# First attention and first FFN put into one block, the FFN's first groups beside the attention's last batch and drain, masks ahead of the bulk of the rows

**Profiler page.** How to read it: one execution, slowest core, us unless ns; L and a number is a source line. 1 busy time by engine, 2 the same in 40 slices (tenths; PEclk the granted TensorE clock), 3 DMA queues, 4 the chain that set the end, 5 groups by cost and what they waited for, 6 DMA issues and landing times.

```text
span 1041.0 us, 21434 instructions
## 1 busy us (share of the span) xinstructions
PE 923.5 (89%) x6695; PEld 727.0 (70%) x6695; DVE 742.5 (71%) x2630; ACT 651.5 (63%) x1879; POOL 478.7 (46%) x716
## 2 busy tenths in 40 slices
PE   3689899899998836899989999979999999999998
PEld 3567777777776624688866666766777767669987
DVE  4599999999999826476532322377877778776785
ACT  2588899899988803422213433336677777787874
POOL 2267787877876645026800020337052111027994
PEclk9799999999999957999999999997999999999999
DMA  8988998998898109502213242437644354204550
GB/s 187 228 193 184 188 200 178 191 196 185 179 180 190 43 11 341 209 1 82 102 52 111 88 130 68 102 76 158 148 77 64 57 136 65 38 7 167 183 183 31
DMA packets 106110, 135.53 MB, mean 130 GB/s; under 512 B 10192, under 2 KB 79760, under 8 KB 105872
## 3 DMA queue, kind: packets, MB, share of 16 engines
q1 hardware_dynamic: 96768, 119.88, 49.4%
q0 software_dynamic: 3072, 8.39, 2.7%
q10 hardware_dynamic: 6160, 5.90, 1.6%
HBM read 79.87 MB, written 16.52 MB: 93 GB/s over the span
## 4 chain that ended last, share of the span: by engine, by line
PE 44%; POOL 5%; DVE 4%; issue 2%; ACT 1%; DMA 1%; DVEq 0%; POOLq 0%; ACTq 0%
PE r_up L1525 7%; PE r_up L836 7%; PE r_up L769 5%; PE r_up L1515 5%; PE r_spare L1468 4%; PE r_down L781 4%; PE r_down L852 3%; PE r_down L1538 3%; POOL p_own L1421 2%; POOL p_wide L1421 2%; PE r_up L1468 1%; DVE x L1005 1%; PE r_spare L828 1%; PE r_up L844 1%; PE r_spare L1475 1%
## 5 line engine op out<-in xcount | busy, mean ns | idle before, releaser
L412 ACT ACTIVATE d_Z<-d_Z,d_negmax 128x256 f32<-128x256 f32 x512 | 253.4, 498 | 46.7 <-DVE d_negmax L498 45.5
L498 DVE CUSTOM_DVE_ANT_0 d_Z<-d_scores,d_bias 128x256 f32<-128x256 f32 x512 | 191.1, 410 | 13.8 <-DMA d_bias<-in_mask_full 7.3
L240 POOL TENSOR_SCALAR d_second<-d_Z,d_coef,minus_lambda 128x256 f32<-128x256 f32 x256 | 142.7, 567 | 34.5 <-PE d_turned L327 23.4
L325 PE MATMUL d_turned<-ident,d_Z 128*128 128x128 f32 x512 | 129.6, 292 | 1.6 <-POOL d_second L240 1.6
L1720 ACT ACTIVATE p_Z<-p_Z,p_small 128x256 f32<-128x256 f32 x256 | 114.9, 500 | 18.6 <-DVE p_small L1883 17.7
L327 PE MATMUL d_turned<-ident,d_second 128*128 128x128 f32 x512 | 122.6, 278 | 0.0
L1883 DVE CUSTOM_DVE_ANT_0 p_Z<-r_up,p_bias 128x256 f32<-128x256 f32 x256 | 97.1, 418 | 11.7 <-PE r_up L1515 11.7
L315 PE MATMUL d_scores<-d_k_st,d_q_st 48*128 48x256 f32 x512 | 65.4, 335 | 42.4 <-DVE d_negmax L498 34.2
L412 ACT ACTIVATION_READ_ACCUMULATOR d_Z<-d_Z,d_negmax 128x1 f32 x512 | 96.8, 189 | 0.0
L769 PE MATMUL r_up<-r_xT,r_Wup 128*128 128x512 f32 x384 | 91.9, 395 | 5.3 <-POOL r_Wdown L685 5.3
L1525 PE MATMUL r_up<-ident,p_Z 128*128 128x128 f32 x512 | 85.3, 290 | 9.4 <-issue 7.7
(11 more groups left out here) (249 smaller groups left out, 2089.2 us busy)
## 6 DMA issues: line engine op xcount, KB each, us to landing
d_bias<-in_mask_full SPq DMA_DIRECT2D x64, 512.0 KB, 7.1
d_k_st<-d_k_src SPq DMA_DIRECT2D x96, 128.0 KB, 5.6
d_q_st<-d_q_src SPq DMA_DIRECT2D x96, 128.0 KB, 6.7
p_own_raw<-in_L_ffn_w SPq DMA_DIRECT2D x10, 1024.0 KB, 7.3
p_wide<-p_k_src SPq DMA_DIRECT2D x48, 128.0 KB, 4.2
p_wide<-p_q_src SPq DMA_DIRECT2D x48, 128.0 KB, 4.3
p_PT<-in_L_ffn_w SPq DMA_DIRECT2D x6, 1024.0 KB, 6.2
r_slots<-r_zeros SPq DMA_DIRECT2D x1, 4992.0 KB, 15.9
```

The lines of the kernel that those rows point to most:

```text
L240: last = nc.gpsimd.tensor_scalar(second[:, v % 2, q, :], Z[:, v % 4, 1, q, :], coef[:, v % 4, q:q + 1], mem["minus_lambda"][:, v % H:v % H ...
L325: nc.tensor.matmul(out, Z[:, u % 4, 0, q, k * P:(k + 1) * P], ident[:], is_transpose=True, start=True, stop=False)
L412: last = nc.scalar.activation(Z[:, u % 4, m, q, :], Z[:, u % 4, m, q, :], ACT.Exp, bias=negmax[:, u % 4, m, q:q + 1], scale=-1.0, accum_ou ...
L498: nc.vector.tensor_tensor_reduce(Z[:, u % 4, m, q, :], psS[u % 2][m][:, q * S:(q + 1) * S], bias[:, u % MASKS, q, :], -1.0, FLT_MAX, ALU.a ...
```

**Timings so far.**

- median of 3 runs: 1046.78 us
- the profiled execution's own time: 1042.71 us
- its span: 1041.0 us
- busy TensorE / VectorE / ScalarE / GpSimd: 923.5 / 742.5 / 651.5 / 478.7 us
- mean granted TensorE clock: 0.959

**Computes.**

```python
def _L0_xattn_ref(...):
    ...
    s1 = jnp.einsum('bhqd,bhkd->bhqk', q1, k1) * SCALE + attn_mask
    s2 = jnp.einsum('bhqd,bhkd->bhqk', q2, k2) * SCALE + attn_mask
    attn = jax.nn.softmax(s1, axis=-1) - lam * jax.nn.softmax(s2, axis=-1)
    out = jnp.einsum('bhqk,bhkd->bhqd', attn, v)
    rms = jnp.sqrt(jnp.mean(out * out, axis=-1, keepdims=True) + EPS)
    out = out / rms * rms_scale
    ...
    return out @ W_o

def _L0_ffn_ref(...):
    ...
    shared = jax.nn.silu(xf @ shared_w1.T) * (xf @ shared_w2.T) @ shared_w3.T
    scores = jax.nn.sigmoid(xf @ router_w.T)
    _, top_idx = jax.lax.top_k(scores + expert_bias, TOP_K)
    ...
    return (shared + routed).reshape(b, s, d)

x = x + jnp.tanh(g_xattn[0]) * _L0_xattn_ref(_layernorm(x, axis=-1), ctx_1024, ctx_1024, ...)
x = x + jnp.tanh(g_ffn[0]) * _L0_ffn_ref(_layernorm(x, axis=-1), ...)
x = x + jnp.tanh(g_xattn[1]) * _L1_xattn_ref(...)
x = x + jnp.tanh(g_ffn[1]) * _L1_ffn_ref(...)
```

**Change tried.** The two blocks become one program per engine. In the attention's loop each engine calls `beside(u)` at the end of turn u: FFN moments and normalised rows of groups 0 to 3 and the split of the first weights go into the last batch (turns 112 to 127), and turns 128 to 139 take `turn_x(0..5)`, `up(0..2)`, `down(0..1)`, ahead of and between batch 7's last steps. The FFN uses the attention's PSUM banks by name. LayerNorm lots are 4, 4, 6 and 2 tiles in place of 2, 2 and 12. At the start masks 4 and 6 go out ahead of the second half's stacks, x is loaded two tiles per batch, and the output weights are loaded and scaled in batch 1. The diff, without pure changes of indentation and cut to its core:

```diff
             load_mask(2)
-            sp.dma_start(raw_o[:], turn_w(A["L0_wo"])).then_inc(loaded["wo"], 16)
-            for dst, src in mem["rms_loads"]:
-                sp.dma_start(dst, src).then_inc(mem["rms_loaded"], 16)
             load_mask(4)
+        load_mask(6)
             stack("K", 0, 1)
             stack("Q", 0, 1)
-            sp.dma_start(X[:, 4:NT, :], xv[:, 4:NT, :]).then_inc(rest_x, 16)
...
-                if i % 2 == 0 and u + 6 < UNITS:
+            if i % 2 == 0 and 0 < u < UNITS - 6:
                     load_mask(u + 6)
+            if i == 4 and b + 2 < B:
+                sp.dma_start(X[:, 2 * b + 4:2 * b + 6, :], xv[:, 2 * b + 4:2 * b + 6, :]).then_inc(rest_x, 16)
+            if u == 8:
+                sp.dma_start(raw_o[:], turn_w(A["L0_wo"])).then_inc(loaded["wo"], 16)
...
-    LOTS = (slice(0, ST), slice(ST, 2 * ST), slice(2 * ST, NT))
+    LOTS = (slice(0, 4), slice(4, 8), slice(8, 14), slice(14, NT))
...
# SyncE
+            if u == UNITS - 16:
...
+                sp.wait_ge(over_with["ctx_split"], B)
         load(0)
...
# GpSimd
+            if u == UNITS - 13:
         root(0)
+            if u in (UNITS - 11, UNITS - 9, UNITS - 5):
+                pool.wait_ge(over_with["filled"], over_with["projected"])
+                split(0, [(UNITS - 11, UNITS - 9, UNITS - 5).index(u)])
...
# TensorE
+            if u == UNITS:
+                pe.wait_ge(over_with["shifted"], 4 * (UNITS - 1))
+                turn_x(0, x_bank[0])
+                turn_x(1, x_bank[1])
+            if u == UNITS + 1:
         pe.wait_ge(x_split, 2)
         pe.wait_ge(w_split, 1)
+                up(0, (0,))
+            if u == UNITS + 2:
+                pe.wait_ge(over_with["shifted"], 4 * UNITS)
+                up(0, (1,))
+            if u == UNITS + 3:
...
+            if u == UNITS + 4:
         pe.wait_ge(x_split, 4)
+                up(1, (0,))
+            if u == UNITS + 5:
+                up(1, (1,))
+            if u == UNITS + 6:
         down(0)
+            if u == UNITS + 7:
...
+            if u == UNITS + 8:
         pe.wait_ge(x_split, 6)
+                up(2, (0,))
+            if u == UNITS + 9:
+                up(2, (1,))
+            if u == UNITS + 11:
         down(1)
...
+        def rest():
+            turn_x(6, x_bank[6])
+            down(2)
+            over_with["result_added"](pe, B - 1)
+            pe.wait_ge(wr_split, 1)
+            route(0, psM[1])
+            pe.wait_ge(x_split, 7)
+            route(1, psM[0])
+            pe.wait_ge(affinity_ready, 1)
+            turn_x(7, x_bank[7])
         pe.wait_ge(affinity_ready, 2)
         pe.wait_ge(x_split, 8)
         route(2, psM[0])
         up(3)
+            route(3, psM[1])
...
# VectorE
+            if u == UNITS - 14:
         moments(0)
+            if u == UNITS - 11:
         normalise(0)
+            if u == UNITS - 10:
         normalise(1)
...
+            if u == UNITS - 8:
+                moments(1)
+            if u == UNITS - 5:
         normalise(2)
+            if u == UNITS - 4:
         normalise(3)
+            if u == UNITS:
+                low(0)
+                low(1)
...
+        def rest(beside_layer):
         add(1)
+            moments(3)
         low(6)
+            normalise(7)
+            add(2)
         low(7)
```

More of the change, by code:

```diff
@@ new lines, in differential @@
+    Wo, OT = sb("Wo", [P, 2, DC, D], F32R), sb("OT", [P, 2, DC, S], F32R)
+    second = sb("second", [P, 2, ST, S])
+    O, sq, ON = sb("O", [P, ST, H, DH]), sb("sq", [P, ST, H, DH]), sb("ON", [P, ST, H, DH])
+    oT = sb("oT", [P, S])
+    small = sb("small", [P, 5 * S])
+    rec = small[:, 0:64].rearrange("p (h m q) -> p h m q", h=H, m=2)
+    ms, rms = (small[:, 64 + 32 * n:96 + 32 * n].rearrange("p (q h) -> p q h", q=ST) for n in range(2))
+    negmax, sums = (small[:, 128 + 16 * n:144 + 16 * n].rearrange("p (a m q) -> p a m q", a=4, m=2) for n in range(2))
@@ new lines, in differential @@
+    psT = [ps(f"turned{a}") for a in range(2)]
+    psO, psM = ps("summed"), ps("spare")
+    small_x, next_x, rest_x = sem("small_x"), sem("next_x"), sem("rest_x")
+    loaded = {n: sem(f"{n}_loaded") for n in ("wq", "wk", "wv", "wo", "ctx")}
+    w_high, w_split = sem("w_high"), sem("w_split")
+    padded, wo_scaled = sem("padded"), sem("wo_scaled")
+    ctx_high, ctx_split = sem("ctx_high"), sem("ctx_split")
+    stats_half, stats_ready, eps_added = sem("stats_half"), sem("stats_ready"), sem("eps_added")
@@ new lines, in differential @@
+    SPARE = [("K", 0, None)]
+    for b in range(-1, B + 1):
+        SPARE += [(n, k, 16 * b + i) for i, n, k, of in (
+            (0, "K", 2 * b + 2, b + 1), (2, "xT", b + 1, b + 1), (4, "Q", 2 * b + 2, b + 1), (6, "V", b + 1, b + 1),
+            (8, "K", 2 * b + 3, b + 1), (10, "oT", b - 1, b - 1), (12, "out", b - 1, b - 1),
+            (14, "Q", 2 * b + 3, b + 1)) if 0 <= of < B and 16 * b + i >= 0]
+    OPENING = [("K", 0, psM), ("xT", 0, psT[0]), ("Q", 0, psT[1]), ("V", 0, psO), ("K", 1, psS[1][0]),
+               ("Q", 1, psS[1][1])]
@@ new lines, in wait_empty, with source, norms, wait @@
+    def wait_empty(eng, name, k):
+        if name == "V":
+            eng.wait_ge(v_ready, k + 1)
+        else:
+            eng.wait_ge(emptied, EMPTIED[name, k])
+    def source(name, k):
+        return {"Q": (q_src[k % 2], SCALE), "K": (k_src[k % 2], 1.0)}.get(name) or split[name]
+    def norms(u, lag):
+        n, r = divmod(u - 13 - lag, HALF)
+        return [n] if r == 0 and 0 <= n < 2 * B else []
+    def wait(eng, s, value):
+        if value > 0:
+            eng.wait_ge(s, value)
@@ new lines, in gpsimd, with split_ctx, root @@
+    def gpsimd(pool, beside):
+        mem["constants"](pool)
+        def split_ctx(b):
+            pool.wait_ge(loaded["ctx"], 16 * (b + 1))
+            if b:
+                pool.wait_ge(filled, max(FILLED["K", 2 * b - 1], FILLED["V", b - 1]))
+            nc.gpsimd.tensor_copy(cT[:, 0], raw_c[:]).then_inc(ctx_high, 1)
+            pool.wait_ge(ctx_high, b + 1)
+            nc.gpsimd.tensor_tensor(cT[:, 1], raw_c[:], f32(cT[:, 0]), ALU.subtract).then_inc(ctx_split, 1)
+        def root(b):
+            pool.wait_ge(stats_ready, b + 1)
+            nc.gpsimd.tensor_scalar(rstd[:], mv[:, :, 1], EPS, None, ALU.add).then_inc(eps_added, 1)
+            pool.wait_ge(eps_added, b + 1)
+            nc.gpsimd.tensor_tensor(rstd[:], rstd[:], mem["minus_half"][:, 0:ST], ALU.pow).then_inc(rstd_ready, 1)
+        split_ctx(0)
+        root(0)
+        nc.gpsimd.memset(V[:, :, :, :, DH:32], 0.0).then_inc(padded, 1)
+        split_ctx(1)
+        root(1)
+        for u in range(1, UNITS + TAIL):
+            b, i = divmod(u, H)
+            v = u - 1
+            if v < UNITS:
+                pool.wait_ge(rec_ready, v + 1)
+                nc.gpsimd.tensor_tensor(coef[:, v % 4, :], rec[:, v % H, 1, :], sums[:, v % 4, 0, :], ALU.mult)\
+                    .then_inc(coef_ready, 1)
+            if v < UNITS:
+                if v == 0:
+                    pool.wait_ge(mem["lam_ready"], 6)
+                pool.wait_ge(coef_ready, v + 1)
+                wait(pool, turned, v - 1)
+                for q in range(ST):
+                    last = nc.gpsimd.tensor_scalar(second[:, v % 2, q, :], Z[:, v % 4, 1, q, :],
+                                                   coef[:, v % 4, q:q + 1], mem["minus_lambda"][:, v % H:v % H + 1],
+                                                   ALU.mult, ALU.mult)
+                last.then_inc(scaled, 1)
+            for n in norms(u, 0):
+                heads = slice(n % 2 * HALF, n % 2 * HALF + HALF)
+                pool.wait_ge(group_done, 2 * n + 2)
+                nc.gpsimd.tensor_tensor(sq[:, :, heads, :], O[:, :, heads, :], O[:, :, heads, :], ALU.mult)\
+                    .then_inc(squared, 1)
+            for n in norms(u, 2):
+                heads = slice(n % 2 * HALF, n % 2 * HALF + HALF)
+                pool.wait_ge(ms_ready, n + 1)
+                nc.gpsimd.tensor_scalar(rms[:, :, heads], ms[:, :, heads], 1.0 / DH, EPS, ALU.mult, ALU.add)\
+                    .then_inc(ms_scaled, 1)
+            for q in range(ST):
+                for n in norms(u, 2 + q):
+                    heads = slice(n % 2 * HALF, n % 2 * HALF + HALF)
+                    pool.wait_ge(ms_scaled, n + 1)
+                    nc.gpsimd.tensor_tensor(rms[:, q, heads], rms[:, q, heads], mem["minus_half"][:, 0:HALF],
+                                            ALU.pow).then_inc(rms_ready, 1)
+            if i == 10 and b + 2 < B:
+                split_ctx(b + 2)
+            if i == 13 and b + 2 < B:
+                root(b + 2)
+            beside(u)
@@ new lines, in scalar, with upper, task @@
+    def scalar(act, beside):
+        act.dma_start(raw_c[:], ctx_v[0]).then_inc(loaded["ctx"], 16)
+        act.dma_start(raw_q[:], turn_w(A["L0_wq"])).then_inc(loaded["wq"], 16)
+        def upper(n):
+            raw, w, name, _ = WEIGHTS[n]
```

(282 more changed lines are left out.)

1127 lines of the change are left out of this document (473 added, 654 removed).

**Forecast.** Two stretches were taken to bound the change: VectorE's mask wait at the start and the seam between attention and FFN. Gains of 6 and 21 us, 27 us off 1046.8 us, gave 1020 us, range 1007 to 1033.

**Effect.** The edit saved 1.6% of the run time.

The changed kernel took 1028.41 and 1028.87 us against a median of 1046.54 us (4 runs) before: ratio 0.9841, 95% interval 0.9809 to 0.9874. Two further executions of it took 1487.97 us (mean granted clock 0.659) and 2912.06 us (1.00); what slowed them is not shown, and the comparison leaves them out and so rests on two executions of the changed kernel. The profiled execution took 1028.41 us; its span is 1026.5 us (1041.0 before). The two traces thus lie 14.5 us apart where the timed medians lie 17.9 us apart: the profiled execution of the kernel before, 1042.71 us, was faster than each of its four timed ones.

A forecast was written before the change was run, and what follows sets the result against it.

The forecast's parts named there:

- the start: Start of the attention: VectorE's 7.34 us wait for a late mask goes, 6 us of it taken as gained.
- the seam: From the attention's last masked score to `up(3)`: 56 us in place of 77, a gain of 21 us.
- the main mechanism: Where attention drains into FFN: three `up` and three `down`, 26 us, run with about 8 us of the drain's own products.
- The last batch: Attention's last batch: VectorE carries FFN moments and normalised rows beside GpSimd's splits, given 5 us of delay.
- the end of it: From batch 7's add to `up(3)`: moments, root, normalising, turning and routing of the last two tiles, about 11 us.
- The third `up`: TensorE between the last masked score and `up(3)`: one of three `up` products, each given 5.64 us.
- What follows: After `up(3)`, nearly all TensorE: starts earlier by the gain and keeps its length.
- one routing product of four: FFN routing: one of four moves behind `up(3)` and changes nothing.

**Why the prediction came out in its range, and which of its steps failed.**

The prediction was 1020 us, in a range of 1007 to 1033 us, as 6 us gained at the start and 21 us at the seam, where the attention's pipeline drains and the FFN begins; the kernel takes 1028.6 us. The direction and the main mechanism held, and the sum was 9 us too hopeful: two steps failed and one term was too small. All three misses went the same way. Between the two traces they come to 12.5 us (5.7 in the attention up to its last batch, 3.3 in the last batch and at the seam, 3.5 behind it); the timed miss is smaller because the profiled execution of the kernel before (1042.71 us) was 3.8 us faster than the median of its timed ones. That the time still fell into the range is owed to the range's width.

**The main cause.** The kernel is faster because the FFN's first products, `up(0)` to `up(2)`, `down(0)` and `down(1)`, run in the holes of the attention's drain. Between 370 and 400 us TensorE was busy for 9.8 us before and is for 25.2 us after. With the FFN's work held behind the drain, and all the rest of the change kept, the kernel took 1043.55 us, 0.9986 (0.9967 to 1.0004) of the time before. The preparation in the last batch and the missing end of a block are therefore worth next to nothing by themselves: they bring the FFN's first product group, `up(0)`, forward from 398.77 to 394.40 us, and its fourth, `up(3)`, from 439.86 to 437.93 us, where the filled drain brings `up(3)` to 421.83 us.

**The drain has a second price, the clock.** With the drain's holes left open in that run, the granted clock was 0.50 to 0.52 (1.2 GHz) from 375 to 390 us, and the work in and just behind them was slow by it: batch 7's projection took 2.90 us, and `up(0)` 7.96 us where `up(1)` took 5.74. With the holes filled the clock was 1.00 from 370 to 390 us, and that projection, at 405.56 us, took 1.68 us. The Trainium skill, "TensorE: Matmul & The Clock Gate", Part 1, says that the throttled state is the default and that activity releases the throttle; the trace agrees, 0.50 in the empty stretch and 1.00 in the filled one.

**The start: 6 us of VectorE's 7.34 us wait for a late mask were taken as gained.** This step failed. The wait went, and at the same masked score of the two traces the changed kernel was 7.1 us ahead at unit 6 and 8.8 us at unit 14, but only 0.3 us at unit 112 of 128, where the last batch begins (a unit is one head of one batch). With the start part alone the kernel took 1047.99 us (ratio 1.0016, 0.9995 to 1.0037); with it undone, and the seam kept, 1026.96 us (0.9808, 0.9779 to 0.9837). What failed is that the prediction put the price of the start part inside the attention at nothing. The 8.4 us went in three places.

The largest is shown. The change also moved the attention's LayerNorm moments, about 1 us of VectorE per batch, from a turn in which VectorE waits for GpSimd's root of the head norms to the next one, in which it waits for nothing; from unit 24 on five batches lost 0.9 us each, 4.5 us in all. With the moments (and GpSimd's LayerNorm root) put back, and the rest of the change kept, the kernel took 1022.18 us (0.9770, 0.9745 to 0.9795) and the lead at unit 112 was 4.3 us. So about half of the start's lead does reach the last batch once the moments stay where they were; in time that run is 4.8 us below the one without the start part, with intervals that just overlap.

A further 2.3 us went between units 14 and 16. There TensorE's timeline and SyncE's, in the changed kernel, read:

```profile
68.09 0.63 PE L318 MATMUL d_scores<-d_k_st,d_q_st 48*128 48x256 f32 x4 [1.80 <-DMA d_q_st<-d_q_src]
```

```profile
48.77 0.51 SPq L192 DMA_DIRECT2D d_raw_o<-in_L_wo  x1
49.32 4.58 SPq L194 DMA_DIRECT2D rms_col<-in_L_xattn_rms_scale  x8
54.02 3.76 SPq L169 DMA_DIRECT2D d_k_st<-d_k_src  x6
57.87 3.83 SPq L169 DMA_DIRECT2D d_q_st<-d_q_src  x6
```

TensorE waits 1.80 us for stacked rows whose load SyncE issued behind eight small ones that took it 4.58 us; before, those eight were issued by 26.8 us, ahead of the first masked score at 29.8 us. That this order is the cause is argued from the trace; it was not tried with the eight loads elsewhere.

The last 1.7 us went between units 16 and 24, and they had been borrowed: VectorE's scaling and split of the output weights stood at 53.30 and 64.97 us before (0.64 and 0.90 us) and stand at 76.52 and 87.35 us now (0.48 and 0.68 us). The lead grew by 1.7 us from unit 6 to unit 14, where they left, and shrank by 1.7 us where they went; that they are the cause of both is read from the traces alone.

**The last batch was given 5 us for the FFN's preparation.** It paid 4.9 us, from 0.3 us ahead at unit 112 to 4.5 us behind at unit 127.

**The seam: from the last masked score to `up(3)`, 51 us in place of 77.** It is 54.3 us (367.57 to 421.83). The term that was too small is the end of it, from batch 7's add to `up(3)`, with 11 us: it took 14.6 (407.27 to 421.83). Three of the routing products, 2.0 us each, stand in that stretch, as well as a slow `down(2)` of 4.57 us at a clock of 0.69 from 410 to 415 us; in two other runs with the drain filled (the start part undone, the moments put back) `down(2)` took 3.10 us and the stretch 13.1 us, so 1.5 us of the miss is this one slow product. The third `up`, given 5.64 us, took 7.36 us at a clock of 0.76, and 7.3 to 7.4 us in those two runs as well.

**What follows was to keep its length, with one routing product of four moved behind `up(3)` at no cost.** This step failed: 3.5 us of the 18.0 were lost by the first product of the experts. From `up(3)` to that product the traces of the kernel before and of the start part alone have 99.5 and 99.6 us, the four with the new order of routing 101.7 to 103.0 us. VectorE's choice of experts needs all four routings. Its first comparison stood ahead of `up(4)`, and now stands behind the start of it (VectorE's lines, before and then after):

```profile
447.42 1.23 DVE L1025 TENSOR_TENSOR r_above<-r_biased 128x1024 f32<-128x1024 f32 x1
```

```profile
431.81 1.23 DVE L1114 TENSOR_TENSOR r_above<-r_biased 128x1024 f32<-128x1024 f32 x1
```

Before, that was 2.0 us ahead of `up(4)` (447.42 for 449.45); now it is 0.8 us behind it (431.81 for 431.05), so the hidden columns that stand behind it in VectorE's program come later. TensorE's timeline of the kernel before, `up(4)` and `down(3)`, and then the same of the changed one:

```profile
449.45 5.63 PE L769 MATMUL r_up<-r_xT,r_Wup 128*128 128x512 f32 x24
457.14 3.14 PE L781 MATMUL r_down<-r_Wdown,r_hidden 128*128 128x256 f32 x24 [2.06 <-DVE r_hidden L990]
```

```profile
431.05 5.73 PE L805 MATMUL d_scores<-r_xT,r_Wup 128*128 128x512 f32 x24
439.97 4.63 PE L817 MATMUL d_turned<-r_Wdown,r_hidden 128*128 128x256 f32 x24 [3.19 <-DVE r_hidden L1079]
```

The wait grew from 2.06 to 3.19 us, and it is 3.18 to 3.20 us in all four traces with the new order. The product behind it grew from 3.14 to 4.63 us, with a granted clock of 0.66 between 440 and 445 us where it was 1.00 before between 457 and 461. Another 1.2 us went at the last `down` before the experts (4.38 us for 3.14, clock 0.72 from 517 to 523 us). These two slow products differ from run to run: with the moments put back the first took 3.13 us behind the same wait, and the last `down` 4.62 us. The order of the routing alone was not put back in a run, so that it is the cause of the longer wait rests on the traces.

**What to carry to other kernels.**

Where two stages of one kernel meet, price the drain of the first by the holes of the engine that is busiest in the second, and put products there whose inputs are ready: preparing those inputs early brought nothing here as long as the products themselves stayed behind the drain. Before booking a gain at the start of a long pipeline, follow it unit by unit to the end, and price every instruction that was moved to make it: each can return a little in every round. An instruction that stands just ahead of a wait may be free only there; moved by one turn, 1 us of VectorE that had cost nothing cost 0.9 us in each of five batches.

**What the runs showed that was not expected.**

Waits of TensorE of the same length left its clock at either level. Behind a wait of 3.18 to 3.20 us at the same place, `down(3)` took 4.6 us in three runs (granted clock 0.66 in the changed kernel's) and 3.13 us at 1.00 in a fourth. Behind one of 2.35 us the last `down` before the experts took 4.4 and 4.6 us in two runs (0.72 and 0.69) and 3.1 us in the four others. So a product of the changed kernel that is slow in one trace need not be slow in the next.

Eight loads of a 16-value column (0.1 KB each) held SyncE's queue for 4.58 us, 0.57 us each; the loads that stack half a batch of rows, 128 KB each, took 0.63 us each (six in 3.76 us). In these rows a load that is a thousand times smaller takes SyncE nearly as long to issue.
